# A symmetric sum T + T' built by ScalarE block copies and VectorE's 32x32 transposition instead of fp32 products on TensorE

## The chip, the cores and the metric

The kernel runs on one core of one Trainium2 chip. The metric is the device time of one execution in microseconds (us), start to end. Three runs of the kernel before took 540.26, 541.14 and 541.62 us; the median is 541.14 us. TensorE is called PE below (its weight load PEld), VectorE DVE, ScalarE ACT, GpSimd POOL, and SyncE's queue, which issues the DMAs, SP.

## The reference

The inputs are 128 graphs of 64 nodes with 512 features, one shared 64x64 adjacency matrix, a bias and four 512x512 weights. Cut to what matters:

```python
# x: (128, 64, 512), adj: (64, 64)
x = _layernorm(x + _L0_gnn_ref(x, adj, adj, bias))        # W = adj * adj;  einsum('bnf,nm->bmf', x, W) + bias
x = _layernorm(x + _L1_gnn_ref(x, adj, W_lang, W_grav, W_V, W_O, gate_logit, log_sigma))

# inside _L1_gnn_ref, for each graph (h is 64 x 512):
z_l = h @ W_lang.T ;  z_g = h @ W_grav.T ;  v = h @ W_V.T
zn  = z_l / max(norm(z_l), 1e-8)
A_l = max(zn @ zn.T, 0) * (1 - eye)                        # similarity
d2  = max(sq + sq.T - 2 * z_g @ z_g.T, 0)                  # squared distance, sq = row norms of z_g
A_g = exp(-d2 / (2 * sigma**2)) * (1 - eye)                # gravity
K   = w_l * row_normalised(A_l * mask) + (1 - w_l) * row_normalised(A_g * mask)
out = (K @ v) @ W_O.T
```

## The kernel before

The 128 graphs go through in 16 groups of 8. A group has four pairs of graphs; the two graphs of a pair lie on the two halves of the 128 partitions (nodes 0 to 63 each), so that a tile of 128 x 512 holds, for each of the 8 graphs, a 64 x 64 matrix of the similarity side and one of the gravity side, side by side.

Setup turns the weights into lower block-triangular factors: W'W is symmetric, so it is written as L + L', with L stored block by block (half of each diagonal block in it). For a group the kernel then needs T = h L h' only, and the full product h (W'W) h' is T + T'. W_V and W_O are multiplied into one matrix M beforehand. Large products are made from fp16 high and low parts, three passes each.

All five engines run programs of their own and meet at semaphores. The order is written out by hand in `iteration` (one for each engine, run for group 0, then in a loop whose body has two groups, then for the last three groups; the last one has no successor). An iteration of group g works on several groups at once: it projects and attends for g and g-1, and prepares the first layer for g+1 and the input scaling for g+2 and g+3. On PE the order of one iteration is: `project` 0 to 2 (the last pass of the third waits for the first-layer data of g+1), `diagonal_blocks`, `mix(nxt, 1)`, `project` 4 to 6, `kernel_t` and `attend` for the group before, `values(0)`, `gram` (which makes T in the PSUM bank `ps_t`), `values(1)`, `values(2)`, `third_norm`, `values(3)`, and then the part around the change:

- ACT's `t_copy` (line 857) copies T from `ps_t` to the SBUF tile `t_sb`.
- POOL's `t_diagonal` (line 1520) multiplies `t_sb` by the identity, DVE's `diagonals` (line 1107) sums the rows of that: the diagonal of T. From it DVE makes the norms (`squared_norms`, line 1111), POOL their inverse roots `rr` (line 1526) and the bias of the exponential (line 1531), and DVE the diagonal matrices `r_sb` (line 1121).
- DVE's `shifted` (line 1116) subtracts the diagonal, row by row, from the gravity side of `t_sb`.
- PE's `symmetrise` (line 636) adds the transposition of `t_sb` to `ps_t`: 16 products of 64 x 64 with the identity in fp32, which the trace shows as 32 MATMUL instructions. `spread` (line 647) then multiplies the mask by `r_sb` into `ps_v`, and `mix(split, 0)` (line 484) begins the first layer for the group after next.
- ACT's `rectify` (line 861) and `exponent` (line 868) read the sum in `ps_t` and write `e_sb`; DVE's `similarities` (line 1128) multiplies the first half by `ps_v`.
- After that ACT's `normalise` (line 890) finishes the output of the group before, four instructions, which wait for `out_shift` (line 1186) on DVE, which waits for POOL's `ln2` (lines 1503 and 1505), which waits for ACT's four `o_squares` (line 885).
- POOL's `x_scale` and `x_back` (lines 1478 and 1482) stand behind `ln2` in POOL's queue. DVE's `x_inverse` (line 1069) waits for `x_back`. `x_low` (line 1486) makes the low parts of the scaled input, 128 x 512, out of two SBUF tiles.
- ACT's `u_high` (line 851) and DVE's `u_low` (line 1091) split the values into parts; DVE's `add_bias` (line 1054, tile `y`) opens the next iteration's work on DVE, `row_factors` (line 1158) and its neighbours follow, and `p_low` (line 1101, tile `p_lo`) is what PE's `project` 5 (line 534) waits for.

Of the kernel before, what the change touches and what calls it, by code (L numbers as in the profile page):

```python
# [29 lines left out]
P = 128  # L30
# [28 lines left out]
def resnorm_graph_kernel(nc, x, adj, bias, w_lang, w_grav, w_v, w_o, gate, log_sigma, out):  # L59
# [20 lines left out]
    with ctx:  # L80
# [30 lines left out]
        e_sb = sb("e_sb", [P, ROWS])  # L111
# [24 lines left out]
        exp_bias = sb("exp_bias", [P, PAIRS])  # L136
        exp_scale = sb("exp_scale", [P, PAIRS])
# [149 lines left out]
        sym_done = sem("sym_done")  # L287
# [3 lines left out]
        exp_bias_ready = sem("exp_bias_ready")  # L291
        relu_ready = sem("relu_ready")
# [25 lines left out]
        spread_clear = sem("spread_clear")  # L318
# [142 lines left out]
        def _(pe):  # L461
# [36 lines left out]
            def project(g, j, first, mixed=None, before=None):  # L498
# [18 lines left out]
                for n, (k, a, b) in enumerate(passes):  # L517
                    if n == len(passes) - 1 and j == 2:
                        pe.wait_ge(ht_turned, g.count(64, 64))
                        if first:  # L520
                            pe.wait_ge(l_turned[0], 160)
                            pe.wait_ge(m_copied, DC)
                        else:
                            pe.wait_ge(relu_ready, g.prev().count(1, 1))
                            pe.wait_ge(exp_ready, g.prev().count(1, 1))
# [42 lines left out]
            def values(g, p, first=False, summed=False):  # L568
# [4 lines left out]
                for n, (k, a, b) in enumerate(passes):  # L573
                    if first and p == 0 and n % 3 == 0:
                        pe.wait_ge(wt_lo, 2 + k + 1)
                    if summed and n == len(passes) - 1:
                        symmetrise_waits(g)
# [40 lines left out]
            def symmetrise_waits(g):  # L618

                pe.wait_ge(t_ready, g.count(1, 1))  # L620
                pe.wait_ge(shifted_ready, g.count(1, 1))

            def symmetrise(g, first):

                for side in range(2):
                    for p in range(PAIRS):
                        if side == 1 and p == PAIRS - 1:
                            pe.wait_ge(r_ready, g.count(1, 1))
                            if first:
                                pe.wait_ge(xbase_ready, 2)  # L630
                            else:
                                pe.wait_ge(sum_ready, g.prev().count(4, 4))
                            pe.sem_inc(spread_clear, 1)
                        for q in range(2):
                            half, at = slice(q * N, (q + 1) * N), p * P + side * N
                            mm = pe.matmul(ps_t[half, at:at + N], t_sb[half, at:at + N], eye2[half, :],  # L636
                                           start=False, stop=True, skip_group_check=True)
                mm.then_inc(sym_done, 1)
# [994 lines left out]
```

## Time and profile before

| | |
|---|---|
| median of 3 runs | 541.14 us (540.26 to 541.62) |
| the profiled execution's own time | 541.22 us |
| its span, first to last instruction | 539.4 us |
| granted PE clock, mean | 0.997 |
| PE busy | 524.1 us, 97% |
| DVE busy | 419.5 us, 78% |
| ACT busy | 387.2 us, 72% |
| POOL busy | 252.4 us, 47% |
| 16 DMA engines, share | 59.3% |

The spans on POOL are rough. Busy shares are means over the whole span. A row of a timeline says when an instruction (or a run of equal ones, x2 and so on) began, how long it lasted, engine, line and operation, what it writes and reads, and in brackets how long its engine had been idle and what ended that. Rows of instructions that follow each other on one engine overlap a little: the next one starts before the one before has ended.

### The profile page before, as it was taken

The page shows a single profiled execution, that of the slowest core. Times are in us where ns is not written, and L with a number is a line of the kernel's source. Part 1 is how long each engine was busy: PE and PEld are TensorE (multiplying, and loading weights), DVE is VectorE, ACT ScalarE, POOL GpSimd, SP SyncE. Part 2 cuts the span into 40 slices and gives each one's busy share as a digit, 9 for nine tenths or more (in the row PEclk, how much of TensorE's full clock was granted, in tenths as well). Part 3 has the DMA queues.
Part 4 walks back from the last instruction along what each step waited for, and adds up shares of the span by engine and source line. Part 5 has one row for each costly group of instructions (what it writes and reads, how often), then busy time and mean ns, then how long its engine had stood idle before and what let it go on. Part 6 is the DMA issues. An engine that isn't in the chain of part 4 may idle for free.

```text
span 539.4 us, 17052 instructions
## 1 busy us (share of the span) xinstructions
PE 524.1 (97%) x6577; PEld 300.2 (56%) x6577; DVE 419.5 (78%) x995; ACT 387.2 (72%) x827; POOL 252.4 (47%) x327
## 2 busy tenths in 40 slices
PE   9998899999999999999999999999999999999994
PEld 7643445646465655655564656556564646556551
DVE  1775759798797969697897969696988979696674
ACT  1677836778777888787887878787888876746463
POOL 0443365646365545647363645556463645424011
PEclk9999999999999999999999999999999999999998
DMA  8964574484756658575646657585746563546204
GB/s 215 284 186 111 120 190 96 128 208 104 212 105 196 144 156 194 165 175 140 188 100 209 122 177 163 165 192 161 174 128 188 109 207 56 153 119 168 79 2 156
DMA packets 100734, 82.85 MB, mean 154 GB/s; under 512 B 73952, under 2 KB 78048, under 8 KB 98656
## 3 DMA queue, kind: packets, MB, share of 16 engines
q1 hardware_dynamic: 100704, 82.44, 59.3%
q8 instruction: 20, 0.33, 0.3%
q14 instruction: 10, 0.08, 0.1%
HBM read 21.27 MB, written 16.78 MB: 71 GB/s over the span
## 4 chain that ended last, share of the span: by engine, by line
PE 78%; DVE 5%; ACT 4%; DMA 4%; POOL 3%; SPq 3%; issue 2%; POOLq 0%; DVEq 0%; ACTq 0%
PE proj L580 20%; PE proj L534 14%; PE ps_k L580 7%; PE ps_t L601 7%; PE proj L546 6%; PE ps_k L534 5%; PE front L484 4%; PE ps_t L636 3%; DMA x_in<-in_x 2%; PE ps_k L546 2%; SPq L376 2%; POOL h_lo L1491 2%; PE front L686 2%; PE ps_v L656 2%; PE ps_t L546 1%
## 5 line engine op out<-in xcount | busy, mean ns | idle before, releaser
L1491 POOL TENSOR_TENSOR h_lo<-y,h_hi 128x512 f16<-128x512 f32 x64 | 75.1, 1194 | 45.0 <-ACT h_hi L840 45.0
L1486 POOL TENSOR_TENSOR x_lo<-x_in,x_hi 128x512 f16<-128x512 f32 x60 | 70.7, 1181 | 53.3 <-ACT x_hi L836 53.1
L580 PE MATMUL proj<-m_hi,ht_lo 128*64 128x512 f16 x384 | 73.4, 379 | 1.0 <-DVE t_sb L1116 1.0
L580 PE MATMUL proj<-m_hi,ht_hi 128*64 128x512 f16 x384 | 73.5, 380 | 0.0
L580 PE MATMUL proj<-m_lo,ht_hi 128*64 128x512 f16 x384 | 73.4, 379 | 0.0
L546 PE MATMUL proj<-ht_turn,l_turn 64*64 64x512 f16 x432 | 70.2, 379 | 0.0
L846 ACT ACTIVATE p_hi<-proj 128x512 f16<-128x512 f32 x96 | 51.5, 594 | 17.8 <-PE proj L546 17.8
L1101 DVE TENSOR_TENSOR p_lo<-proj,p_hi 128x512 f16<-128x512 f32 x96 | 60.2, 682 | 1.7 <-ACT p_hi L846 1.7
L851 ACT ACTIVATE uv<-proj 128x512 f16<-128x512 f32 x48 | 28.7, 597 | 40.6 <-PE proj L580 39.1
L1497 POOL TENSOR_TENSOR ve<-mv,eps_ln 128x2 f32<-128x2 f32 x32 | 7.3, 229 | 105.6 <-DVE mv L1080 105.6
L1091 DVE TENSOR_TENSOR uv<-proj,uv 128x512 f16<-128x512 f32 x48 | 33.1, 689 | 24.5 <-ACT uv L851 24.5
L1054 DVE SCALAR_TENSOR_TENSOR y<-front,xinv,bias_b 128x512 f32<-128x512 f32 x60 | 43.3, 743 | 4.7 <-PE front L484 3.4
L840 ACT ACTIVATE h_hi<-y 128x512 f16<-128x512 f32 x64 | 38.4, 632 | 9.3 <-DVE y L1086 9.0
L830 ACT ACTIVATE x_in<-x_in,xscale 128x512 f32<-128x512 f32 x60 | 43.0, 721 | 2.0 <-POOL xscale L1478 2.0
L890 ACT ACTIVATE o<-o,nmr,rstd 128x512 f32<-128x512 f32 x60 | 44.2, 823 | 0.0
L601 PE MATMUL ps_t<-p_hi,ht_hi 128*64 128x128 f16 x512 | 43.8, 219 | 0.2 <-DVE o L1174 0.2
L601 PE MATMUL ps_t<-p_lo,ht_hi 128*64 128x128 f16 x512 | 43.8, 219 | 0.0
L601 PE MATMUL ps_t<-p_hi,ht_lo 128*64 128x128 f16 x512 | 43.8, 219 | 0.0
L885 ACT ACTIVATE o_square<-o,omean 128x512 bf16<-128x512 f32 x60 | 42.5, 715 | 0.4 <-DVE omean L1182 0.4
L1073 DVE BATCH_NORM_STATS2 stats<-y 128x6 f32<-128x512 f32 x64 | 42.0, 680 | 0.0
L825 ACT ACTIVATE x_square<-x_in 128x512 bf16<-128x512 f32 x60 | 37.3, 633 | 6.0 <-issue 3.7
L534 PE MATMUL proj<-ht_hi,l_lang_lo 128*128 128x512 f16 x96 | 36.4, 379 | 2.1 <-issue 2.1
(275 smaller groups left out, 1662.6 us busy)
## 6 DMA issues: line engine op xcount, KB each, us to landing
x_in<-in_x SPq DMA_DIRECT2D x32, 512.0 KB, 7.2
h<-y SPq DMA_DIRECT2D x16, 1024.0 KB, 5.3
out<-o SPq DMA_DIRECT2D x15, 1024.0 KB, 5.2
ht_turn<-ht_hi SPq DMA_DIRECT2D x16, 192.0 KB, 5.0
ht_turn<-ht_lo SPq DMA_DIRECT2D x16, 192.0 KB, 3.4
ht_turn<-ht_hi SPq DMA_DIRECT2D x16, 128.0 KB, 5.1
ht_turn<-ht_lo SPq DMA_DIRECT2D x16, 128.0 KB, 4.2
w_raw_lang<-in_L_gnn_W_lang SPq DMA_DIRECT2D x4, 256.0 KB, 3.4
```

What stands on the lines that cost most here:

```text
L534: pe.matmul(unit_bank[j][:, :], a[s][:, blk(k, c), :], b[g.parity][:, k, :], start=(n == 0), stop=False, skip_group_check=True)
L546: return pe.matmul(unit_bank[4 * side + c][cols, :], w, x, start=start, stop=True, skip_group_check=True)
L580: mm = pe.matmul(value_bank[p][q * N:(q + 1) * N, :], a[g.parity][:, k, rows:rows + N], b[:, k, :], start=(n == 0), stop=(n == len(passes) ...
L601: mm = pe.matmul(ps_t[q * N:(q + 1) * N, p * P:(p + 1) * P], t[g.parity][:, c, b * N:(b + 1) * N], a[:, c, b, :, :].rearrange("p s n -> p ...
L830: act.activation(x_in[g.parity][:, p, :], x_in[g.parity][:, p, :], ACT.Copy, scale=xscale[g.parity][:, 0:1]).then_inc(xscaled_ready, 1)
L846: act.activation(p_hi[:, j % 4, :, j // 4, :], by_batch(unit_bank[j]), ACT.Copy).then_inc(phi_ready, 1)
L885: act.activation(o_square[:, p, :], o[:, p, :], ACT.Square, scale=D ** -0.5, bias=omean[:, p:p + 1], accum_out=ovar[:, p:p + 1]).then_inc( ...
L890: act.activation(o[:, p, :], o[:, p, :], ACT.Identity, scale=rstd2[:, p:p + 1], bias=nmr2[:, p:p + 1]).then_inc(out_ready, 1)
L1054: dve.scalar_tensor_tensor(out=y[:, MIXED[p], :], in0=front[p % 2][:, :], scalar=xinv[g.parity][:, 0:1], in1=bias_b[:, :], op0=ALU.mult, o ...
L1101: dve.tensor_tensor(p_lo[:, j % 4, :, j // 4, :], by_batch(unit_bank[j]), p_hi[:, j % 4, :, j // 4, :], ALU.subtract).then_inc(plo_ready, 1)
L1486: pool.tensor_tensor(x_lo[:, p, :], x_in[g.parity][:, p, :], x_hi[:, p, :], ALU.subtract).then_inc(xlo_ready, 1)
L1491: pool.tensor_tensor(h_lo[:, MIXED[n], :], y[:, MIXED[n], :], h_hi[:, MIXED[n], :], ALU.subtract).then_inc(hlo_ready, 1)
```

## The change

T + T' is no longer made by PE in `ps_t`, but in SBUF, in the new tile `s_sb`. DVE's transposition turns each block of 32 x 32 by itself, so the 64 x 64 matrices first need their off-diagonal blocks swapped. ACT does that: `keep_blocks` copies all of `t_sb` (after the shift) to `z_sb`, and `swap_blocks` overwrites the off-diagonal blocks with four instructions on 32 partitions and 256 columns each. Then DVE turns `z_sb` into `s_sb` (`turned`) and adds `t_sb` (`symmetric_sums`). The products of `symmetrise` are gone; PE keeps only the waits that `spread` needs. `rectify` on ACT is gone, its maximum with zero goes into DVE's `similarities`; the four exponentials with a bias each become one without, since the subtraction of the diagonal from both sides comes out of the shifted sum itself (POOL's `distance_bias` is gone). `e_sb` is now half as wide.

The order on ACT, DVE and POOL changes with it. On ACT `keep_blocks` stands ahead of `u_high(1)`, `swap_blocks` ahead of `u_high(2)`, the last two `o_squares` behind `u_high(2)`, and `x_high(3)` behind `exponent`. On DVE `shifted` stands ahead of `squared_norms`, `diagonal_matrices` ahead of `u_low(1)`, `similarities` ahead of `u_low(3)`, and `out_shift` at the end.

```diff
+            def keep_blocks(g):
+                act.wait_ge(shifted_ready, g.count(1, 1))
+                act.activation(z_sb[:, :], t_sb[:, :], ACT.Copy).then_inc(z_ready, 1)
+            def swap_blocks(g):
+                act.wait_ge(z_ready, g.count(5, 1))
+                halves = [tile[:, :].rearrange("p (b c j) -> p c b j", b=GB, c=2) for tile in (z_sb, t_sb)]
+                for q in range(2):
+                    for c in range(2):
+                        rows, others = (slice(q * N + i * 32, q * N + i * 32 + 32) for i in (c, 1 - c))
+                        act.activation(halves[0][rows, 1 - c, :, :], halves[1][others, c, :, :], ACT.Copy).then_inc(z_ready, 1)
...
             def shifted(g):
+                dve.wait_ge(diag_ready, g.count(1, 1))
                 dve.tensor_tensor(of_side(t_sb, 1), of_side(t_sb, 1), over_columns(small_of_side(diag, 1), PAIRS),
                                   ALU.subtract).then_inc(shifted_ready, 1)
+            def turned(g):
+                dve.wait_ge(z_ready, g.count(5, 5))
+                dve.transpose(out=s_sb[:, :], in_=z_sb[:, :]).then_inc(turned_ready, 1)
+            def symmetric_sums(g):
+                dve.wait_ge(turned_ready, g.count(1, 1))
+                dve.tensor_tensor(s_sb[:, :], s_sb[:, :], t_sb[:, :], ALU.add).then_inc(s_ready, 1)
...
-                dve.tensor_tensor(of_side(a_sb, 0), of_side(e_sb, 0), by_slot(ps_v), ALU.mult).then_inc(sim_ready, 1)
+                dve.scalar_tensor_tensor(out=of_side(a_sb, 0), in0=of_side(s_sb, 0), scalar=0.0, in1=by_slot(ps_v),
+                                         op0=ALU.max, op1=ALU.mult).then_inc(sim_ready, 1)
...
-                for p in range(PAIRS):
-                    at = slice(p * P + N, p * P + P)
-                    exp = act.activation(e_sb[:, at], ps_t[:, at], ACT.Exp, scale=cexp[:, 0:1], bias=exp_bias[:, p:p + 1])
-                exp.then_inc(exp_ready, 1)
+                act.wait_ge(s_ready, g.count(1, 1))
+                act.activation(by_slot(e_sb), of_side(s_sb, 1), ACT.Exp, scale=cexp[:, 0:1]).then_inc(exp_ready, 1)
```

DVE, from the diagonal of T to the end of an iteration with `x_inverse` in it (`xinv`), before. `uv` is what `u_low` writes, `a_sb` the similarities, `nmr` what `out_shift` writes:

```order
L1107 TENSOR_REDUCE diag<-t_diag 128x8 [waits tdiag_ready]
L1111 TENSOR_SCALAR nsq<-diag,eps_nsq 128x4 [waits diag_ready]
L1116 TENSOR_TENSOR t_sb<-t_sb,diag 128x4x64
L1091 TENSOR_TENSOR uv<-proj,uv 128x512 [waits uhi_ready]
L1121 TENSOR_TENSOR r_sb<-eye,rr 128x256 [waits rr_ready]
L1063 ISA
L1064 TENSOR_SCALAR xbase<-front 128x1 [waits xnorm_done]
L1186 SCALAR_TENSOR_TENSOR nmr<-omean,rstd 128x4 [waits rstd2_ready]
L1091 TENSOR_TENSOR uv<-proj,uv 128x512 [waits uhi_ready]
L1069 RECIPROCAL xinv<-xback 128x1 [waits xback_ready]
L1091 TENSOR_TENSOR uv<-proj,uv 128x512 [waits uhi_ready]
L1128 TENSOR_TENSOR a_sb<-e_sb,ps_v 128x4x64 [waits spread_done,relu_ready]
```

And the same place after the change (lines are those of the changed kernel):

```order
L1122 TENSOR_TENSOR r_sb<-eye,rr 128x256 [waits rr_ready]
L1081 TENSOR_TENSOR uv<-proj,uv 128x512 [waits uhi_ready]
L1112 ISA
L1113 STREAM_TRANSPOSE s_sb<-z_sb 128x512 [waits z_ready]
L1118 TENSOR_TENSOR s_sb<-s_sb,t_sb 128x512 [waits turned_ready]
L1053 ISA
L1054 TENSOR_SCALAR xbase<-front 128x1 [waits xnorm_done]
L1081 TENSOR_TENSOR uv<-proj,uv 128x512 [waits uhi_ready]
L1059 RECIPROCAL xinv<-xback 128x1 [waits xback_ready]
L1129 SCALAR_TENSOR_TENSOR a_sb<-s_sb,ps_v 128x4x64 [waits spread_done,s_ready]
L1081 TENSOR_TENSOR uv<-proj,uv 128x512 [waits uhi_ready]
L1188 SCALAR_TENSOR_TENSOR nmr<-omean,rstd 128x4 [waits rstd2_ready]
```

Two instructions came in ahead of `xbase`, `nmr` went from the middle to the end, and the last multiplication changed places with the last `uv`.

ACT, from the copy of T on, before. `o_square` are the squares of the output, `x_hi` the high parts of the input, `e_sb` the rectified part and the exponentials, `o` the normalised output:

```order
L857 ACTIVATE t_sb<-ps_t 128x512 [waits sim_ready,gram_done]
L851 ACTIVATE uv<-ps_k 128x512 [waits proj_done]
L885 ACTIVATE o_square,ovar<-o,omean 128x512 [waits omean_ready] x2
L851 ACTIVATE uv<-proj 128x512 [waits proj_done]
L885 ACTIVATE o_square,ovar<-o,omean 128x512 [waits omean_ready] x2
L851 ACTIVATE uv<-proj 128x512 [waits proj_done]
L836 ACTIVATE x_hi<-x_in 128x512 [waits xscaled_ready,l0_done]
L851 ACTIVATE uv<-proj 128x512 [waits proj_done]
L861 ACTIVATE e_sb<-ps_t 128x4x64 [waits sym_done]
L868 ACTIVATE e_sb<-ps_t,exp_bias,cexp 128x64 [waits exp_bias_ready,sym_done]
L868 ACTIVATE e_sb<-ps_t,exp_bias,cexp 128x64 x3
L890 ACTIVATE o<-o,nmr,rstd 128x512 [waits nmr2_ready] x4
```

And after:

```order
L833 ACTIVATE uv<-ps_k 128x512 [waits proj_done]
L873 ACTIVATE o_square,ovar<-o,omean 128x512 [waits omean_ready] x2
L844 ACTIVATE z_sb<-t_sb 128x512 [waits shifted_ready]
L833 ACTIVATE uv<-proj 128x512 [waits proj_done]
L853 ACTIVATE z_sb<-t_sb 32x8x32 [waits z_ready]
L853 ACTIVATE z_sb<-t_sb 32x8x32 x3
L833 ACTIVATE uv<-proj 128x512 [waits proj_done]
L873 ACTIVATE o_square,ovar<-o,omean 128x512 [waits omean_ready] x2
L833 ACTIVATE uv<-proj 128x512 [waits proj_done]
L857 ACTIVATE e_sb<-s_sb,cexp 128x256 [waits s_ready]
L818 ACTIVATE x_hi<-x_in 128x512 [waits xscaled_ready,l0_done]
L878 ACTIVATE o<-o,nmr,rstd 128x512 [waits nmr2_ready] x4
```

Five copies now stand ahead of the second pair of `o_square`, and the second pair has moved behind the third `uv`.

## Rows read from the trace of the kernel before

**Rows 1.** Windows: us from the span's start, then busy time by engine.
```profile
98.31:457.80 359.49, 359.13 (x4826) 206.98 (x4824) 302.18 (x697) 283.05 (x605) 190.95 (x241) 1.00 0.62 159
```

**Rows 2.** Chain that ended last, around one symmetric sum: start us, us, what.
```profile
316.07 1.08 PE ps_t L636 x32
318.23 3.99 PE proj L534 x18
```

**Rows 3.** Timeline of ACT, one iteration from the copy of T; the last row is earlier.
```profile
308.31 0.60 ACT L857 ACTIVATE t_sb<-ps_t 128x512 f32<-128x512 f32 x1 [0.94 <-PE ps_t L601]
310.90 0.60 ACT L851 ACTIVATE uv<-proj 128x512 f16<-128x512 f32 x1
311.39 0.71 ACT L885 ACTIVATE o_square<-o,omean 128x512 bf16<-128x512 f32 x1
...
312.71 0.19 ACT L885 ACTIVATION_READ_ACCUMULATOR o_square<-o,omean 128x1 f32 x1
313.49 0.60 ACT L851 ACTIVATE uv<-proj 128x512 f16<-128x512 f32 x1 [0.59 <-PE proj L580]
...
317.19 0.38 ACT L861 ACTIVATE e_sb<-ps_t 128x256 f32<-128x256 f32 x1 [0.49 <-PE ps_t L636]
317.47 1.29 ACT L868 ACTIVATE e_sb<-ps_t,exp_bias,cexp 128x64 f32<-128x64 f32 x4
318.63 2.93 ACT L890 ACTIVATE o<-o,nmr,rstd 128x512 f32<-128x512 f32 x4
...
297.46 1.16 ACT L840 ACTIVATE h_hi<-y 128x512 f16<-128x512 f32 x2
```

**Rows 4.** Timeline of POOL in the same iteration.
```profile
308.98 1.27 POOL L1520 TENSOR_TENSOR t_diag<-t_sb,eye 128x512 f32<-128x512 f32 x1 [0.38 <-ACT t_sb L857]
...
314.86 0.19 POOL L1482 TENSOR_TENSOR xback<-xscale,wscale 128x1 f32<-128x1 f32 x1
...
322.91 1.16 POOL L1486 TENSOR_TENSOR x_lo<-x_in,x_hi 128x512 f16<-128x512 f32 x1 [0.24 <-ACT x_hi L836]
```

**Rows 5.** Timeline of DVE in the same iteration.
```profile
310.28 0.69 DVE L1107 TENSOR_REDUCE diag<-t_diag 128x8 f32<-128x512 f32 x1
...
311.14 0.42 DVE L1116 TENSOR_TENSOR t_sb<-t_sb,diag 128x256 f32<-128x256 f32 x1
...
318.58 1.41 DVE L1054 SCALAR_TENSOR_TENSOR y<-front,xinv,bias_b 128x512 f32<-128x512 f32 x2 [0.47 <-PE front L484]
...
323.30 0.79 DVE L1158 TENSOR_TENSOR cfac<-dinv,rk 128x8 f32<-128x8 f32 x1
...
325.98 1.88 DVE L1101 TENSOR_TENSOR p_lo<-proj,p_hi 128x512 f16<-128x512 f32 x3
```

**Rows 6.** Timeline of an earlier iteration, DVE, then PE, then ACT.
```profile
108.68 1.41 DVE L1054 SCALAR_TENSOR_TENSOR y<-front,xinv,bias_b 128x512 f32<-128x512 f32 x2 [0.56 <-DMA h<-y]
...
112.97 1.13 DVE L1149 TENSOR_SCALAR degm<-degr 128x8 f32<-128x8 f32 x1
...
114.37 0.17 DVE L1158 TENSOR_TENSOR cfac<-dinv,rk 128x8 f32<-128x8 f32 x1
...
116.43 1.88 DVE L1101 TENSOR_TENSOR p_lo<-proj,p_hi 128x512 f16<-128x512 f32 x3
...
117.17 0.39 PE L534 MATMUL proj<-ht_hi,l_grav_hi 128*128 128x512 f16 x1 [0.19 <-DVE p_lo L1101]
...
128.57 0.60 ACT L857 ACTIVATE t_sb<-ps_t 128x512 f32<-128x512 f32 x1 [0.88 <-PE ps_t L601]
```

**Rows 7.** Costliest groups of instructions: busy us, mean ns of one.
```profile
L1091 DVE TENSOR_TENSOR uv<-proj,uv 128x512 f16<-128x512 f32 x48 | 33.1, 689 | 24.5 <-ACT uv L851 24.5
```

**Rows 8.** Timelines of the first group (PE) and of the last (DVE).
```profile
74.86 0.41 PE L580 MATMUL proj<-m_hi,ht_lo 128*64 128x512 f16 x2 [1.05 <-DVE t_sb L1116]
...
524.32 0.42 DVE L1166 TENSOR_TENSOR ks_sb<-c_sb 128x256 f32<-128x256 f32 x1
```

**Rows 9.** Chain that ended last, near its end.
```profile
525.59 0.61 PE ps_v L656 x16
```

More of the change, by code:

```diff
@@ L566, in diagonal_blocks, with values @@
                 mm.then_inc(proj_done, 2)
-            def values(g, p, first=False, summed=False):
+            def values(g, p, first=False, spread_next=False):
                 pe.wait_ge(plo_ready, g.count(8, 5 + p))
@@ L575, in values @@
                         pe.wait_ge(wt_lo, 2 + k + 1)
-                    if summed and n == len(passes) - 1:
-                        symmetrise_waits(g)
+                    if spread_next and n == len(passes) - 1:
+                        spread_waits(g, first)
                     for q in range(2):
@@ L616, in last_gram, with spread_waits @@
                 mm.then_inc(gram_done, 1)
[L618 to L625, printed above, removed]
-                    for p in range(PAIRS):
[L627 to L638, printed above, removed]
+            def spread_waits(g, first=False):
+                pe.wait_ge(r_ready, g.count(1, 1))
+                if first:
+                    pe.wait_ge(xbase_ready, 2)
+                else:
+                    pe.wait_ge(sum_ready, g.prev().count(4, 4))
             def spread(g, mixed=None, third=None):
@@ L752, in iteration @@
                         third_norm(g, third, first)
-                    values(g, 3, summed=True)
-                    symmetrise(g, first)
+                    values(g, 3, first, spread_next=True)
                     spread(g, split, third)
@@ L760, in iteration @@
                     last_residual(g, 1)
-                    symmetrise_waits(g)
-                    symmetrise(g, first)
+                    spread_waits(g)
                     spread(g)
@@ L963, in iteration @@
                         o_squares(before, 1)
+                    keep_blocks(g)
                     u_high(g, 1)
+                    swap_blocks(g)
+                    u_high(g, 2)
                     if has_prev:
@@ L1345, in iteration @@
                     diagonals(g)
+                    shifted(g)
                     squared_norms(g)
-                    shifted(g)
                     if first:
                         u_low(g, 0)
+                    diagonal_matrices(g)
                     u_low(g, 1)
-                    diagonal_matrices(g)
+                    turned(g)
+                    symmetric_sums(g)
                     if has_square:
                         x_base(third, x_norm_bank)
-                    if has_prev:
-                        out_shift(before)
                     u_low(g, 2)
@@ L1358, in iteration @@
                         x_inverse(third)
+                    similarities(g)
                     u_low(g, 3)
-                    similarities(g)
+                    if has_prev:
+                        out_shift(before)
                 else:
@@ L1572, in iteration @@
                 inverse_norm(g)
-                distance_bias(g, first)
                 norm_factors(g, first)
```

52 lines of the change are left out of this document (19 added, 33 removed).

## The prediction

> **What bounds the kernel now.** I read the windows first. Between the second and the fourteenth copy of T, PE is busy for 359.13 of 359.49 us [rows 1]: twelve iterations of 29.96 us each (29.90 in all but the first two), with PE without a gap. The chain that ended last shows the same inside one iteration: product after product, with the 32 instructions of the symmetric sum among them for 1.08 us [rows 2]. Taken alone that says that what goes from PE comes off the time: 16 groups by 1.08 us are 17.3 us.
>
> Then I read the timelines of the other engines, to see how far behind PE they are. Two things are to be seen. First, DVE is not idle in any useful sense: the first `p_lo` of an iteration starts at 325.98, which is 17.67 us after the copy of T at 308.31 [rows 3, 5], and the product that needs it stands right behind it. In an earlier iteration, where DVE began `y` late at 108.68, the product already waits 0.19 us for `p_lo` [rows 6]. So the ring "copy of T, DVE's work, `p_lo`, product, next copy of T" is as long as PE's own sequence, to within 0.3 us. Second, that ring holds a collision: POOL's `x_lo` starts at 322.91, and DVE's `cfac` takes 0.79 us in that time and ends with it, against 0.17 us elsewhere [rows 4 to 6]; in the earlier iteration it is `degm` that takes 1.13 us.
>
> **The change part by part.** All times below count from the start of the copy of T, 308.31.
>
> *PE* loses 1.08 us in each group. `spread` and `mix` move up by that; the wait for `r_sb` is met early. If DVE kept pace, an iteration would take 29.90 - 1.08 = 28.82 us.
>
> *Diagonal and shift.* POOL's `t_diag` ends at 1.94, DVE's row sum runs 1.97 to 2.66 [rows 4, 5], and the shift, now directly behind it, takes 0.42 [rows 5]: it ends at 3.12.
>
> *ACT's copies.* ACT has finished its first two squares by then and waits for the shift. `keep_blocks` is 512 columns out of SBUF; two such instructions take 1.16 us, 0.63 and 0.53 of it for the further one [rows 3], so the next may start at 3.16 + 0.53 = 3.69. `u_high(1)`, 0.49 from start to start (310.90 to 311.39 [rows 3]), gives 4.18. The trace shows no copy of 256 columns between SBUF tiles. Lower bound: 0.28 from start to start, as for 256 columns out of PSUM (317.19 to 317.47 [rows 3]); upper bound: 0.53, as for 512 columns out of SBUF. I take 0.31, near the lower, since 512 columns out of SBUF cost only 0.04 more than out of PSUM. Four are 1.24 (1.1 to 2.1): ACT is free at 5.42.
>
> The Trainium skill (ScalarE: Activation LUTs, What ACT_TABLE_LOAD costs) gives 186 ns + 0.833 ns a column for an ACTIVATE with immediate scale and bias, less about 93 ns of overlap: an estimate of 0.31 us each, so the sum would be the same; for 512 columns the trace agrees with it (0.63 us against 0.61). It speaks against four small copies, as more than half of each is fixed.
>
> *The squares.* This is the step that I hold to be decisive. `u_high(2)` can start at 5.42 (its values are there at 5.18 [rows 3]), the second pair of squares at 5.91. The pair takes 1.51 from the start at 311.39 to the end of the last read at 312.90 [rows 3]; it ends at 7.42, against 4.59 before. POOL's queue behind it is `ln2`, `x_scale`, `x_back`: from 312.90 to 315.05 [rows 3, 4], 2.15 us. So `xback` is there at 9.57; before it was there at 6.74, long ahead of DVE's next `y` at 10.27 [rows 5].
>
> *DVE.* The transposition starts at 5.5. The trace has none. Lower bound 0.42, the 256-column operation [rows 5]; upper bound 1.27, POOL's 512-column one [rows 4]; I take 0.69, as for other 512-column operations of DVE [rows 7]. With the sum (0.69), `xbase` and `uv` it is done by 7.8, and DVE stands at `x_inverse` until 9.57. So both new DVE instructions are hidden under that wait; the transposition would have to take well over 2 us to count. Behind the waiting instruction stand, in this order, `similarities`, `u_low(3)`, `out_shift` and all of the next iteration. The reciprocal, one of 0.42, one of 0.69 and the small `nmr`, overlapped, are some 1.25 us: DVE begins `y` at 10.85, against 10.27 before, 0.6 later. PE has the mixed rows ready at 318.23 - 1.08, at 8.84.
>
> *To `p_lo`.* From `y` to the first `p_lo` it is 7.40 with a collision of 0.62 (325.98 - 318.58), and 7.75 with one of 0.96 (116.43 - 108.68) [rows 5, 6]. ACT's four outputs wait for `out_shift` now and begin at 10.9 instead of 10.32, and POOL's `x_lo` follows 4.28 after them (322.91 - 318.63 [rows 3, 4]), at 15.2. DVE is then 4.3 us past the start of `y`, as in the earlier iteration (112.97 - 108.68), so the full collision stays: 10.85 + 7.75 = 18.6.
>
> *To the next copy of T.* With PE waiting for `p_lo`, 128.57 - 116.43 = 12.14 [rows 6]. An iteration takes 30.7 us instead of 29.9. PE then waits about 1.9 us in each, more than it saved.
>
> *The sum.* Twelve iterations have `x_inverse` and run from a copy of T to the next inside rows 1: 12 x 30.7 = 368.4 against 359.5, +8.9. The first group: PE's wait of 1.05 for the shift [rows 8] falls away in part, but `xbase` comes behind the transposition and DVE enters the next iteration about 2 us later, where the collision has less to hit: +1.1, from 0 to 2. The last three groups have no `x_inverse`: two stretches win the full 1.08 each, and the last only about 0.5, as its `kernel_t` on PE starts at 525.59 and `ks_sb` (done at 524.74 [rows 8, 9]) would be the later one: -2.6. Together +7.4. The profiled execution took 541.22, 0.08 above the median: 541.2 + 7.4 = 548.6, rounded to 548.
>
> The second rule that bears on this is the port. The Trainium skill (SBUF — State Buffer, Who interferes with whom) says that a DVE instruction with two SBUF inputs, or in a two-port mode, and a POOL instruction block each other, the one that starts first keeping the port. The trace agrees: `cfac` ends with `x_lo` (0.79 against 0.17 us). By the rule the new sum of two SBUF tiles could collide as well; POOL has nothing of size between 5 and 7.4.
>
> **The rivals.**
>
> *PE's saving shows in full.* For it: rows 1, PE without a gap. Against it: `p_lo` already holds PE where DVE is 0.3 us late. 541.2 - 17.1 = 524. Only if `x_inverse` doesn't wait, which would need ACT's copies to be nearly free.
>
> *No change.* The ring comes out at 29.9 to 30.1: ACT's copies at the lower bound or below (on 32 partitions of 128) take 0.3 off, and `x_lo` collides with less than 0.96. 12 x 30.05 = 360.6, with the ends -1.5: 541.2 + 1.1 - 1.5 = 541. I give it 11 in 100.
>
> *Faster, by the port.* `x_lo` comes 0.6 later than before. If at that moment DVE holds the port, or is in an instruction with one input and gets past `norm_rows` first, POOL waits instead of DVE, and the 0.96 us come back: `p_lo` at 17.6, an iteration of 29.75, 12 x 29.75 = 357.0, and 541.2 - 2.5 - 1.5 = 537. It decides from a ring below 29.95. For it: the collision lands on different instructions in rows 5 and 6. Against it: it found one to hit in both, the row of small operations is long, and everything that moves `x_lo` moves DVE with it. With the full saving above, 12 in 100.
>
> *Slow transposition.* It has 4.07 us from 5.5 to 9.57, less 1.5 for the sum, `xbase` and `uv`. Above 2.5 us, every further us costs 12 us: 3.3 us would give 558. No row speaks for it; 4 in 100. The Trainium skill (VectorE: DVE Perf Modes, The three transpose paths) has 311 ns for 128x128 in bf16; an estimate from it for 512 columns, one cycle each, is 0.7 us, which would leave it hidden.
>
> **How the numbers follow.** The forecast has 73 in 100. Its own range: a ring of 30.3 to 31.1 (copies at 0.28 or at 0.53; the collision 0.6 or 1.1) gives 543.5 to 553.5. About 0.3% is what a measurement of this kernel can tell from no change, 1.6 us here. Slower by more: 0.77 (the forecast and the slow transposition); within: 0.11; faster: 0.12. The range of 540 to 553 takes in "no change" and leaves out the faster cases and the slowest.
>
> **What would show it.** In the changed profile: DVE's `x_inverse` preceded by some 1.8 us of idle time that POOL's `xback` ends; `y` starting 10.8 to 10.9 after the copy of T; PE idle 1.5 to 2 us before `project` 5 with `p_lo` as the releaser, twelve times; copies of T 30.7 apart in the middle and 28.8 apart after the fourteenth. PE busy would fall by some 17 us while the span grows. It is wrong if the copies of T come less than 30 us apart, if the transposition takes over 2 us, or if the swap copies take well under 0.28.

## The result, and the profile after

The changed kernel takes 560.54 us (median of 4 runs, 559.6 to 562.94) against 541.38 beside it (4 runs): ratio 1.0355, 95% interval 1.0322 to 1.0389. The forecast was 548, with 540 to 553 as its range. The sign was right, the size was not.

In the profiled execution (561.13 us, span 559.3) PE is busy for 517.7 us, 6.4 less than before, in a span 19.9 longer. The windows between the second and the fourteenth copy of T, and then to the fifteenth (us, then busy by engine as in [rows 1]):

```profile
103.52:476.67 373.15, 353.34 (x4442) 196.83 (x4440) 311.21 (x721) 295.52 (x617) 188.86 (x229) 1.00 0.61 154
476.67:507.57 30.90, 29.28 (x370) 15.81 (x368) 25.93 (x58) 18.51 (x38) 12.02 (x15) 1.00 0.48 125
```

Before, PE had no gap there [rows 1]; now 19.8 of 373.15 us are empty at an unchanged clock. One iteration on four engines, ACT, then POOL, DVE and PE (columns as in [rows 3]):

```profile
321.14 0.60 ACT L839 ACTIVATE t_sb<-ps_t 128x512 f32<-128x512 f32 x1 [0.83 <-PE ps_t L599]
...
324.31 0.63 ACT L844 ACTIVATE z_sb<-t_sb 128x512 f32<-128x512 f32 x1 [0.68 <-DVE t_sb L1107]
324.85 0.58 ACT L833 ACTIVATE uv<-proj 128x512 f16<-128x512 f32 x1
325.45 1.73 ACT L853 ACTIVATE z_sb<-t_sb 32x256 f32<-32x256 f32 x4
327.21 0.60 ACT L833 ACTIVATE uv<-proj 128x512 f16<-128x512 f32 x1
327.83 0.72 ACT L873 ACTIVATE o_square<-o,omean 128x512 bf16<-128x512 f32 x1
...
329.43 0.20 POOL L1506 TENSOR_TENSOR ve<-ovar,eps_ln 128x4 f32<-128x4 f32 x1 [3.40 <-ACT o_square L873]
...
331.31 0.19 POOL L1485 TENSOR_TENSOR xback<-xscale,wscale 128x1 f32<-128x1 f32 x1
...
337.03 1.16 POOL L1489 TENSOR_TENSOR x_lo<-x_in,x_hi 128x512 f16<-128x512 f32 x1 [0.31 <-ACT x_hi L818]
...
327.21 0.71 DVE L1113 STREAM_TRANSPOSE s_sb<-z_sb 128x512 f32<-128x512 f32 x1 [0.65 <-ACT z_sb L853]
...
331.54 0.16 DVE L1059 RECIPROCAL xinv<-xback 128x1 f32<-128x1 f32 x1 [2.22 <-POOL xback L1485]
...
332.63 1.40 DVE L1044 SCALAR_TENSOR_TENSOR y<-front,xinv,bias_b 128x512 f32<-128x512 f32 x2
...
337.35 0.86 DVE L1160 TENSOR_TENSOR cfac<-dinv,rk 128x8 f32<-128x8 f32 x1
...
340.09 1.88 DVE L1091 TENSOR_TENSOR p_lo<-proj,p_hi 128x512 f16<-128x512 f32 x3
...
340.83 0.39 PE L532 MATMUL proj<-ht_hi,l_grav_hi 128*128 128x512 f16 x1 [1.59 <-DVE p_lo L1091]
```

Read it downwards. `keep_blocks` waits for the shift. The four swap copies end 6.0 us after the start of the copy of T. The first instruction of `ln2` (tile `ve`) waits 3.40 us on POOL for the last square, and `xback` ends at 10.36. DVE has made transposition and sum long before and stands idle 2.22 us for `x_back`. `y` starts 11.49 after the copy of T, against 10.27 in [rows 5], and the first `p_lo` 18.95 against 17.67. PE stands still 1.59 us for that `p_lo`. The next copy of T is at 352.23, 31.09 on.

Where the 19.9 us went, by the distances between copies of T in both profiles:

| stretch | before | after | difference | forecast |
|---|---|---|---|---|
| start to first | 66.90 | 67.27 | +0.37 | 0 |
| first to second | 31.41 | 36.25 | +4.84 | +1.1 |
| second to fourteenth, 12 iterations | 359.49 | 373.15 | +13.66 | +8.9 |
| fourteenth to fifteenth | 29.86 | 30.90 | +1.04 | -1.08 |
| fifteenth to sixteenth | 26.30 | 25.60 | -0.70 | -1.08 |
| sixteenth to end | 25.44 | 26.13 | +0.69 | -0.5 |

### The profile page after: what moved, and what is told of

Its sections match the earlier page's. It is cut to its first block, busy times and chain, and to the rows that moved or that the text cites. A ratio compares the mean times of both kernels' runs of the same rounds, so it can differ in the third digit from the quotient of the medians.

```text
span 559.3 us, 16033 instructions
## 1 busy us (share of the span) xinstructions
PE 517.7 (93%) x6065; PEld 287.0 (51%) x6065; DVE 434.8 (78%) x1026; ACT 404.0 (72%) x843; POOL 249.9 (45%) x311
## 4 chain that ended last, share of the span: by engine, by line
PE 30%; DVE 25%; issue 13%; POOL 12%; ACT 9%; DMA 5%; SPq 5%; DVEq 1%; POOLq 0%; ACTq 0%
PE ps_t L599 6%; PE proj L532 6%; PE ps_k L578 6%; DVE stats L1063 4%; DVE p_lo L1091 3%; PE proj L544 3%; POOL t_diag L1523 3%; DVE y L1076 3%; POOL rstd L1508 2%; ACT z_sb L853 2%; POOL h_lo L1494 2%; SPq L375 2%; PE ps_k L544 2%; DVE y L1044 2%; DMA o<-in_L_gnn_W_O 2%
## 5 line engine op out<-in xcount | busy, mean ns | idle before, releaser
L818 ACT ACTIVATE x_hi<-x_in 128x512 f16<-128x512 f32 x60 | 37.3, 628 | 2.2 <-PE front L483 1.4
L532 PE MATMUL proj<-ht_hi,l_grav_hi 128*128 128x512 f16 x48 | 18.3, 382 | 21.7 <-DVE p_lo L1091 21.7
```

The source lines that it names most:

```text
L532: pe.matmul(unit_bank[j][:, :], a[s][:, blk(k, c), :], b[g.parity][:, k, :], start=(n == 0), stop=False, skip_group_check=True)
```

## The experiments

Eighteen kernels. Below, "ring" is the distance between copies of T in the middle of a profile (the mean of ten; 29.90 before, 31.10 after), and the "first interval" is the one from the first copy of T to the second. Times are medians. The ratio in brackets is to runs of the kernel before that were made beside the experiment, with its 95% interval.

### Which queue holds x_back

**base_early**, from after:
```
-  turned(g); symmetric_sums(g); x_base(third, ...)
+  x_base(third, ...); turned(g); symmetric_sums(g)
```


> The changed kernel with x_base ahead of the transposition on DVE. Theory of the queue (DVE stands at x_inverse for x_back, which stands behind ln2 and so behind ACT's late squares on POOL): nothing changes in the twelve iterations, 31.09 us each, as x_scale stays behind ln2; in the first group PE's wait of 1.97 us for xbase goes. 558.5 us, 2 below the changed kernel. Rival (xbase itself, behind the transposition, is what holds x_scale and so x_inverse): the twelve iterations get shorter too, by about 1 us each, 547.

560.2 us (ratio 1.0316, 1.0255 to 1.0377), ring 31.10, wait for `x_back` unchanged; the first interval is 34.02 instead of 36.25. So `xbase` isn't what is late in the ring, but it is in the first group. The expected 558.5 lies within the four runs (556.82 to 561.62).

**scale_early**, from base_early, on POOL:
```
-  ln2(before); x_scale(third); x_back(third)
+  x_scale(third); x_back(third); ln2(before)
```


> As base_early, and on POOL x_scale and x_back ahead of ln2. Theory of the queue: DVE no longer waits at x_inverse; y starts when out_shift has its rstd, about 9.75 us after the copy of T instead of 11.49, an iteration takes 29.35, and the kernel some 537.5 us. Rival (DVE's own work, the two new instructions of 0.7 each, sets the ring): x_inverse's wait only moves to the next semaphore, 31 us an iteration, 558.

546.56 us (1.0100, 1.0039 to 1.0161), ring 30.01, no wait for `x_back` left. The mechanism of the forecast, `x_back` behind squares and `ln2`, is confirmed: its removal gives back 13.6 us. But 537.5 and a ring of 29.35 were expected: a second bound lies right behind the first.

**squares_early**, from after, on ACT:
```
-  keep_blocks; u_high 1; swap_blocks; u_high 2; o_squares 2, 3; u_high 3
+  o_squares 2, 3; keep_blocks; u_high 1; swap_blocks; u_high 2, 3
```


> The changed kernel with all four squares ahead of the copies on ACT. Theory of the queue: ln2 and x_back come earlier, but the copies and the transposition about 1 us later, and now xbase behind the transposition holds x_scale; y starts at 10.75 instead of 11.49, 30.35 us an iteration, 551.5 us. If only ACT's total work counted, nothing would change: 560.5.

552.01 us (1.0191, 1.0139 to 1.0244), ring 30.24: as expected, with 0.3 us of the wait for `x_back` left.

### What the new instructions cost

**turn_twice**, from after:
```
+  dve.transpose(out=spare, in_=z_sb)
   dve.transpose(out=s_sb, in_=z_sb)
```


> The kernel after, with the 32x32 transposition made twice on VectorE, first into a tile that nobody reads. It prices 0.7 us more of VectorE's work between the swap copies and the sum. Theory (in twelve iterations the copies on ScalarE, ln2 and x_back on GpSimd set when x_inverse may run, and VectorE waits 2.2 us for x_back): nothing in the twelve steady iterations, still 31.1 us, the wait for x_back down from 2.2 to 1.5; 0.7 us in the first group, where TensorE waits for xbase, and 0.7 us near the end: 561 to 562.5 us. Rival (VectorE's work is on the ring): 0.7 us in each iteration, 31.8, and 570 us.

561.89 us (1.0357, 1.0323 to 1.0391), as expected; ring 31.09 with the wait for `x_back` at 1.6, first interval 37.07 (+0.82). The transposition of 128x512 fp32 takes 0.71 us and is hidden.

**swap_full**, from after:
```
-  act.activation(z[rows, 1 - c], t[others, c], ACT.Copy)
+  act.activation((z if q == 0 else spare)[:, 1 - c], t[:, c], ACT.Copy)
```


> The kernel after, with the four swap copies of ScalarE reading and writing all 128 partitions instead of 32 each, 256 columns in the same pattern, so that none of them changes partitions; two write a tile that nobody reads, so its T' is wrong. Theory (a copy whose partitions start elsewhere than its neighbour's begins only when that one has ended, and so do the u_high and o_square behind them): 0.31 us each instead of 0.43, the next u_high and square 0.1 earlier too, 0.6 to 0.8 us less from the copy of T to x_back, ring 30.3 to 30.5 us instead of 31.09, 550 to 554 us. Rival (a strided copy of 256 columns takes 0.43 us wherever it starts): no change, ring 31.1 and 560 us.

552.66 us (1.0200, 1.0166 to 1.0234), ring 30.28, both as expected. (This kernel leaves half of the swap out, so its values are wrong.) ACT's timeline in it:

```profile
319.26 0.63 ACT L845 ACTIVATE z_sb<-t_sb 128x512 f32<-128x512 f32 x1 [0.68 <-DVE t_sb L1107]
319.80 0.58 ACT L834 ACTIVATE uv<-proj 128x512 f16<-128x512 f32 x1
320.27 0.71 ACT L853 ACTIVATE z_sb<-t_sb 128x256 f32<-128x256 f32 x2
320.89 0.71 ACT L853 ACTIVATE spare<-t_sb 128x256 f32<-128x256 f32 x2
321.50 0.58 ACT L834 ACTIVATE uv<-proj 128x512 f16<-128x512 f32 x1
321.98 0.71 ACT L873 ACTIVATE o_square<-o,omean 128x512 bf16<-128x512 f32 x1
```

Four copies take 1.23 us from start to start, 0.31 each, as the forecast had it; in the changed kernel four copies of a quarter of the partitions take 1.76 (325.45 to 327.21), 0.44 each. A single copy lasts about as long in both (0.40 and 0.41). What is lost is the overlap: each copy starts only when the one ahead has ended. Both `u_high` beside the copies lose it too (0.60 and 0.62 to the next start, instead of 0.47 and 0.48). Together that is 0.82 us of the ring.

The edit changes three things at once: the number of partitions, the partition on which a copy starts against its neighbour, and that against its own input. The traces speak against the first. The square behind `u_high(2)` has all 128 partitions, as that `u_high` has, and still doesn't overlap it; but `u_high` reads PSUM, so that this square is the first instruction after the copies that reads SBUF. In combo, below, two `u_high` follow the copies: they overlap each other (1.08 us for both), and the square again begins only behind their end. This fits an instruction that is held when it reads or writes SBUF from another first partition than the last one that did. No run separates the starts from the shift between a copy's own input and output.

**few_products**, from before:
```
   for side, p in the symmetric sum:
+      if side == 0 or p < PAIRS - 1: continue
```


> The kernel before, with 2 of the 16 products of the symmetric sum left (the sum is left out for the other blocks): what PE's saving is worth by itself. Theory of the ring (DVE from the copy of T to the first p_lo is nearly as long as PE): an iteration falls from 29.90 to about 29.2, not to 28.9; 530 us. If PE alone bounds the kernel before: 16 x 0.95, 526 us.

533.28 us (0.9833, 0.9783 to 0.9882), 3 us over the expected 530, with a ring of 29.22, as the ring theory had it. 14 of the 16 products are gone (this kernel leaves most of the sum out), with nothing put in their place, and an iteration is 0.68 us shorter. In its profile `symmetrise` takes 0.11 us on PE from its start to that of the next product, against 0.93 before. So 0.82 is saved, and 0.12 of it goes in front of the product that needs `p_lo`: it starts 0.34 us behind the one ahead instead of 0.22, just after `p_lo` has ended. The profile shows no idle time there, as PE's busy time runs on to the modelled ends of its products.

### The first group

**first_diag**, from after, on POOL in the first iteration:
```
-  x_low 0, 1, 2; t_diagonal; inverse_norm; norm_factors
+  t_diagonal; x_low 0; inverse_norm; norm_factors; x_low 1, 2
```


> The kernel after, with t_diagonal of the first group ahead of the three x_low on GpSimd (two of these go behind rr and rk). Theory (the first group lost 4.5 us because TensorE, no longer busy with the products, waited 2.5 us for the diagonal matrices, which wait for rr, nsq, diag and GpSimd's t_diag, and then 2.0 us for xbase behind the transposition): the interval from the first copy of T to the second falls from 36.25 to 31.5 to 33 us, the twelve behind it stay at 31.1, 556 to 557.5 us. Rival (something else sets the first group, as front or p_lo): the interval stays above 35 and the time at 560.

556.16 us (1.0259, 1.0217 to 1.0302), as expected; first interval 31.89, but the second 32.22 instead of 31.09. What PE waited for in after, first group:

```profile
76.71 0.41 PE L578 MATMUL proj<-m_hi,ht_lo 128*64 128x512 f16 x2 [2.52 <-DVE r_sb L1122]
79.66 0.66 PE L631 MATMUL ps_v<-r_sb,w_spread 64*64 64x256 f32 x1 [1.97 <-DVE xbase L1054]
```

The 2.52 are gone, of the 1.97 there are 1.7 left.

**before_diag**, the same edit in the kernel before:

> The kernel before with t_diagonal of the first group ahead of the three x_low, as first_diag did with the kernel after. Theory (the first group waits for GpSimd's t_diag in both): TensorE waited 1.05 us for the shift and 0.16 for xbase there, so 1.2 us less in the first interval (31.41 to 30.2) and 540 us, a difference at the edge of what the comparison can tell. Rival (the x_low moved back come late for the mixing and take it back): 541 or more.

541.51 us (0.9996, 0.9983 to 1.0009), first interval 31.49: a miss. PE's waits for shift and `xbase` went, and waits of 1.4 us for `ht_turn` and 0.8 for `p_lo` came.

### What holds the ring once x_back is early

**combo**, from after: the edits of base_early, scale_early and first_diag, and
```
-  keep_blocks; u_high 1; swap_blocks; u_high 2      (u_low 1 ahead of turned)
+  keep_blocks; swap_blocks; u_high 1; u_high 2      (u_low 1 behind the sum)
```


> The kernel after with four moves: x_base ahead of the transposition, x_scale and x_back ahead of ln2, t_diagonal ahead of the x_low in the first group, and the four swap copies ahead of u_high(1), with u_low(1) behind the sum. Theory (the whole ring hangs on the order, not on the transposition; with scale_early's order the ring was 30.07 us, and VectorE waited 0.6 us in it for the swap copies): ring 29.4 to 29.9 us, first interval 32 us, 536 to 541 us, at or under the kernel before. Rival (u_high(1) now comes late for TensorE, or the h<-y transfer that y waits for already sets the ring): ring 30.1 or more and 543 to 546 us.

546.82 us (1.0095, 1.0048 to 1.0141), ring 30.03, by turns 29.78 and 30.39: near the rival's numbers, but not for its reasons. `y` waits for the transfer in two iterations only. In the others DVE's `nmr` starts 9.6 us after the copy of T, 0.04 behind the end of POOL's `rstd`, whose `ln2` has waited 2.00 us for the last square.

**combo_twice**, combo with the edit of turn_twice:

> The kernel of combo with the transposition made twice on VectorE, as turn_twice did with the kernel after. Theory (in combo no wait for x_back is left, so VectorE's own work from the copy of T to p_lo sets the ring, and the transposition lies on it): 0.6 us in each of twelve iterations, ring 30.7 us on the mean, 554 to 556 us, where the same edit in the kernel after cost 0 to 1.5. Rival (combo's ring is set by the h<-y transfer, by TensorE or by ScalarE's copies): ring at 30.1, 547 to 549 us.

548.03 us (1.0121, 1.0097 to 1.0145), ring 30.39. 0.36 us an iteration for an instruction of 0.6: neither theory. The whole time is only 1.2 us longer, as the third interval (30.37 for 33.29) and the one from the fourteenth to the fifteenth copy of T (28.93 for 31.31) are shorter here.

**sum_pool**, combo with the sum on POOL:
```
-  symmetric_sums(g)                                  (VectorE)
+  pool.wait_ge(turned_ready, ...); pool.tensor_tensor(s_sb, s_sb, t_sb, ALU.add)   behind x_back
```


> The kernel of combo with the symmetric sum made by GpSimd behind x_back, where it waits 2 us for the squares, and no longer by VectorE (the last group's stays on VectorE). Theory (VectorE's work sets the ring): 0.6 us less of it in each of twelve iterations, ring 29.4 to 29.6 us, near the 29.2 that TensorE needed in few_products, 538 to 541 us, at the kernel before or just under it. Rivals: GpSimd takes 1.2 us and more for the sum, similarities and the exponentials wait for it and give half of it back (29.8, 543 us); or y waits for the h<-y transfer instead (30.0, 546 us).

545.93 us (1.0077, 1.0052 to 1.0103), ring 30.03, not moved at all: a miss. `nmr` starts 9.6 us after the copy of T as in combo, behind the same `rstd` and the same squares, with DVE's sum or without it. **combo_sq** and **sum_pool_sq** are combo and sum_pool with squares_early's order:

> The kernel of combo with all four o_squares of ScalarE ahead of keep_blocks. In combo and sum_pool the operation that VectorE takes last ahead of y is nmr of out_shift, which starts 0.04 us behind GpSimd's rstd, and that waits for the fourth o_square: 9.6 us behind the copy of T in both, whether VectorE has the sum or not, and that is why sum_pool's expectation missed. With the squares early rstd is no wait any more, and the copies for the transposition come 0.4 us later. Theory (two chains of nearly one length, VectorE's own with transposition and sum, and the squares with rstd): with VectorE's sum left in, its own chain takes over at the same length, ring 29.9 to 30.2 us, 545 to 548 us. Rival (the squares alone set combo's ring): 29.4 to 29.6 and 538 to 541 us.

> The kernel of sum_pool with all four o_squares of ScalarE ahead of keep_blocks: both chains of combo_sq shortened at once. Theory (two chains of one length): y 9.1 to 9.3 us behind the copy of T, 9.8 where the loop's branch falls ahead of it, ring 29.3 to 29.6 us, close to the 29.2 of few_products, 537 to 541 us, as fast as the kernel before or up to 4 us faster. Rival (y waits for the h<-y transfer, or for TensorE's mixing, whatever is taken away on the three other engines): ring 29.8 or more and 543 us or more.

546.62 (1.0083, 1.0056 to 1.0111) and 546.71 us (1.0098, 1.0081 to 1.0116), rings 30.23 and 30.24: combo_sq as expected, sum_pool_sq at its rival's numbers. With 0.6 us less on DVE there is no difference. The reason stands in sum_pool_sq's timelines, POOL, then DVE:

```profile
319.80 1.02 POOL L1507 TENSOR_TENSOR rstd<-ve,minus_half 128x4 f32<-128x4 f32 x1
320.83 1.16 POOL L1488 TENSOR_TENSOR x_lo<-x_in,x_hi 128x512 f16<-128x512 f32 x1
...
320.10 0.68 DVE L1081 TENSOR_TENSOR uv<-proj,uv 128x512 f16<-128x512 f32 x1
320.86 1.15 DVE L1188 SCALAR_TENSOR_TENSOR nmr<-omean,rstd 128x4 f32<-128x4 f32 x1
321.93 1.40 DVE L1044 SCALAR_TENSOR_TENSOR y<-front,xinv,bias_b 128x512 f32<-128x512 f32 x2
```

`nmr`, four columns wide, takes 0.15 us in after. Here it starts 0.03 us behind `x_lo` and ends with it, and `y` stands behind it. In combo_sq `nmr` takes 0.96 beside an `x_lo` that began 0.2 earlier, in combo_twice 1.13. With less work DVE only met `x_lo` earlier in its length: its end set `y`. (In scale_early, combo and sum_pool `nmr` is short, 0.16. There `degm`, 0.17 elsewhere, takes 1.02 us beside the next `x_lo`.)

**port_wait**, from after, and **port_clear** (from combo_sq) and **port_clear_pool** (from sum_pool_sq), on POOL:
```
+  pool.wait_ge(deg_ready, ...)     # cfac made; all three kernels
   x_low(split, 0)
   ...
+  pool.wait_ge(nmr2_ready, ...)    # nmr made; the last two
   x_low(split, 3)
```


> The kernel after, with GpSimd's x_low(split, 0) waiting until VectorE has made cfac. In after x_lo begins at 337.03 and lasts 1.16 us, and cfac (128x8), begun 0.3 us later, takes 0.86 us instead of 0.17, which puts p_lo off by 0.69. Theory (a small operation of VectorE stands still until the x_lo beside it ends): cfac 0.17, ring 31.09 - 0.69 = 30.4 us, 551 to 553 us. Rival (the time only moves on to c_sb, ks_sb or p_lo, or the later x_lo holds TensorE's mixing): 31.1 and 560 us.

562.64 us (1.0375, 1.0349 to 1.0402), ring 31.23: the rival, the time only moves on. DVE in it:

```profile
339.03 0.17 DVE L1160 TENSOR_TENSOR cfac<-dinv,rk 128x8 f32<-128x8 f32 x1
339.12 1.84 DVE L1076 TENSOR_SCALAR y<-y,mv,rstd 128x512 f32<-128x512 f32 x2
340.87 0.68 DVE L1164 TENSOR_TENSOR c_sb<-a_sb,cfac 128x512 f32<-128x512 f32 x1
```

`cfac` is down from 0.86 to 0.17, and the two `norm_rows` behind it are up from 0.99 to 1.84: the block moved by one instruction.

> The kernel of combo_sq (VectorE still makes the sum) with the wait of port_wait and a second one: x_low(split, 3) waits for nmr. In combo_sq and combo_twice rstd releases nmr on VectorE and x_lo on GpSimd at the same moment, x_lo begins 0.04 us earlier, and nmr takes 1.13 to 1.15 us instead of 0.16, with y behind it. Theory (two such collisions, 1.0 and 0.7 us, kept the ring of all reordered kernels at 30.1 to 30.2, whatever was taken from VectorE or ScalarE): ring down to what TensorE needs, 29.2 to 29.6 us, 536 to 540 us. Rival (VectorE's transposition and sum still bound it): ring 29.8 or more, 543 us or more.

538.95 us (10 runs; 0.9961, 0.9944 to 0.9978), ring 29.56: 0.4% faster than the kernel before, as expected. `nmr` takes 0.15 again. As `cfac`'s block only moved on, the 0.67 come from the wait for `nmr`. (The expectation says that `rstd` releases both in combo_sq; there it is ACT's `x_hi` that releases `x_lo`.)

> The kernel of sum_pool_sq (the sum on GpSimd) with the same two waits of x_low. Theory: VectorE has 0.6 us less than in port_clear; where TensorE bounds that one at 29.2 to 29.4 us, this brings nothing more, 535 to 539 us and at most 1 us from port_clear; where VectorE bounds it, this one is 6 to 7 us faster. Rival (GpSimd, with the sum and its waits, is late with x_lo for TensorE): slower than port_clear by 3 us or more.

543.54 us (12 runs; 1.0022, 0.9994 to 1.0050), ring 29.91, by turns 29.71 and 30.20: 4.6 us slower than port_clear, though DVE has less to do. Its `y` follows an idle time of 0.71 or 0.23 us that no instruction ends:

```profile
318.65 1.41 DVE L1044 SCALAR_TENSOR_TENSOR y<-front,xinv,bias_b 128x512 f32<-128x512 f32 x2 [0.71 <-issue]
```

In every second iteration the end of the loop's body lies at that place. scale_early, combo and sum_pool have this idle time, port_clear hardly has it; why, no run tells. So the rival had the size, and its reason (`x_lo` late for PE) is not shown.

**sides_wait** (from after) and **sides_clear** (from port_clear):
```
+  pool.wait_ge(ks_ready, ...)      # ks_sb made, in place of the wait for cfac
   x_low(split, 0)
```


> The kernel after, with GpSimd's x_low(split, 0) waiting until VectorE has made ks_sb, and not only cfac as in port_wait. There cfac fell from 0.86 to 0.17 us, but the two norm_rows behind it (y<-y, from SBUF to SBUF) rose from 0.99 to 1.84 beside the same x_lo, so that ring and time did not move (31.23, 562.6). Theory (x_lo holds up VectorE's work between SBUF tiles, small or large, and not p_lo, which reads PSUM: beside the later x_lo it takes 0.6 each as ever): cfac 0.17, norm_rows 0.99, p_lo 0.7 earlier, ring 30.4 us, 551 to 554 us. Rival (p_lo or the second x_lo now pays it): ring 31.1 and 560 us or more.

557.42 us (1.0307, 1.0260 to 1.0354), ring 30.68 where 30.4 was expected. `cfac` takes 0.17 and `norm_rows` 1.00, `p_lo` starts 0.7 earlier in the iteration, and beside `x_lo` it takes its usual 0.6 from one start to the next; but part of the gain goes in DVE's new wait of up to 0.7 us for `p_hi`, and the time is 3 us over the range expected.

> The kernel of port_clear with x_low(split, 0) behind ks_sb instead of cfac. Theory: norm_rows 0.99 instead of 1.84, p_lo up to 0.85 earlier, and TensorE, 236.6 of 240 us busy in port_clear, becomes the bound: ring 29.2 to 29.3 instead of 29.57, 534 to 537 us, under the kernel before by 1%. Rival (x_lo now comes late for GpSimd's h_lo or TensorE's mixing, or the stall at the loop's branch that scale_early, combo and port_clear_pool show comes back with 0.7 us in every second iteration): ring 29.6 or more, 539 us or more.

532.51 us (6 runs, 529.49 to 534.07; 0.9828, 0.9789 to 0.9868), ring 29.07, 8.5 us under the kernel before and a little better than expected. PE, DVE, ACT, POOL in the window 200 to 440:

```profile
200.00:440.00 240.00, 239.91 (x3054) 135.27 (x3050) 210.84 (x495) 205.29 (x428) 129.66 (x156) 1.00 0.65 166
```

PE is without a gap again, with 0.83 us less in each iteration (29.2 and 28.97 by turns). This is what the change brings in this order, with the transposition and the sum on the engines where the change put them. The new order and the waits were not run without the change; in the kernel before PE is busy for all 240.00 us of the same window, so that they had no gap to close there.

## Why the prediction was wrong

Right were the direction, the decisive step and its chain: ACT's copies push the squares, these push `ln2` and `x_back`, DVE waits (1.8 us forecast, 2.22 measured), `y` and `p_lo` come later, and PE loses more than the products cost. The transposition at 0.69 (0.71) and hidden, `keep_blocks` ready for its successor at 3.69 (3.71), and 12.14 from `p_lo` to the next copy of T (12.14) held too. The failed step is the size of some terms of the sum, that of the swap copies and those at both ends of the kernel above all:

- **The swap copies, 0.31 each: 0.44, and the instructions behind them lose their overlap.** `xback` came at 10.36 instead of 9.57. swap_full shows the whole of it, 0.82 us of each iteration, 552.66 us for 560.54. The upper bound 0.53 held the value; the choice between the bounds, by columns alone, was the error, and the rival "no change" even set the copies of 32 partitions below the lower one. The remark that more than half of each small copy is fixed does not fit the forecast's own 0.31 either: with 0.53 for 512 columns, an estimate of the fixed part of it is 0.09. Only without the overlap, at 0.44, is it half.
- **From `y` to `p_lo`, 7.75 for a full collision: 7.46.** `x_lo` lengthened `cfac` by 0.69, where the forecast had 0.96. This error of 0.29, and 0.15 less from `xback` to `y` (1.13 for 1.28), partly covered the first, so the ring was missed by 0.4 (31.10 for 30.7), 4.8 us in twelve iterations.
- **The first group, +1.1: +4.84.** The forecast looked at DVE's entry into the next iteration. Missed was PE: without the products it came to `spread` about 2 us earlier and waited 2.52 us for `r_sb`, which was ready no sooner than before (9.39 us after the copy of T, 9.34 before), and then 1.97 for `xbase`. base_early takes 2.2 off the interval, first_diag 4.4 (with 1.1 given back in the next one).
- **Fourteenth to fifteenth, -1.08: +1.04.** `y` waited 1.39 us for the transfer from `y` to `h`, and `ks_sb` took 1.26 beside `h_lo`:

```profile
487.81 1.41 DVE L1044 SCALAR_TENSOR_TENSOR y<-front,xinv,bias_b 128x512 f32<-128x512 f32 x2 [1.39 <-DMA h<-y]
...
494.25 1.26 DVE L1168 TENSOR_TENSOR ks_sb<-c_sb 128x256 f32<-128x256 f32 x1
```

  In first_diag neither is there (`ks_sb` 0.42) and the stretch takes 28.93, as it does in scale_early (28.94) and combo_twice (28.93): nearly the forecast 28.8. Twelve other profiles of the changed kernel's family show 30.8 to 31.3, one 29.50. What decides when the transfer lands stays open, and with it the cause of this term.
- **The end, -1.08 and -0.5: -0.70 and +0.69.** At the end `kernel_t` waits 1.0 us for `ks_sb`, a wait that the forecast saw coming and sized smaller. No run was made on this.
- **PE's saving, 1.08 each: 0.93.** The row's 1.08 runs to the modelled end of the last product, beside which the next one already runs. `symmetrise` takes 0.93 to the start of the next product, and where PE has neither products nor a gap an iteration takes 28.97 (sides_clear, every second one), not 28.82. In the changed kernel this made no difference in the ring, as `p_lo` sets it. But PE's busy time fell by 6.4 us and not by the 17 that the forecast named as a sign.

So of the 12.5 us that were missed, 4.8 lie in the twelve iterations and 7.7 around them. The ring of 31.10 lies at the upper end of the forecast's own range for it and would have given about 553; what took the time beyond 553 are the ends. The range was too narrow because it let the ring vary and hardly the ends. (The sum itself came to 548.6, which rounds to 549.)

The "faster, by the port" rival rested on something real that was priced for one collision only. With the order of the last kernels, both collisions and the wait for `x_back` gone, the saving on PE shows: 8.5 us, of some 15 for sixteen times 0.93.

Beside `x_lo`, `nmr` went from 0.15 to 1.15 us, `cfac` from 0.17 to 0.86 and the pair of `norm_rows` from 0.99 to 1.84, while `p_lo`, with one input in PSUM, stayed at 0.6 from one start to the next. The Trainium skill (SBUF — State Buffer, Who interferes with whom) has the rule for this: a DVE instruction with two SBUF inputs contends with a POOL instruction that reads SBUF, and one in a two-port mode contends with POOL; whichever issues first keeps the shared port for its whole length, while DVE instructions with at most one SBUF input outside these modes pass. The runs agree.

## What to carry to other kernels

Work taken from the busiest engine pays only as far as the next ring: follow the moved work through every queue behind it (here ACT's squares, POOL's `ln2`, DVE's `x_inverse`) and put the small instructions that others wait for ahead of the long ones that nobody waits for. When less work on an engine changes nothing, look for an instruction that is longer than its own kind elsewhere in the same trace; here two waits on POOL, with no work removed, were worth 14 us (combo_sq to sides_clear). Price a stretch of its own for the first and the last groups, where the queues stand differently.

## What the runs showed of the hardware

- ACT copies of 32x256 that change their first partition from one to the next take 0.44 us from start to start, copies of 128x256 that all start on the same one 0.31; a copy alone lasts 0.41 and 0.40. Two 128x512 instructions near the copies lose 0.13 and 0.14 us of overlap, one of them only at the first read of SBUF behind them. A copy of a quarter of the partitions isn't shorter.
- A transposition of 32x32 blocks over 128x512 fp32 takes DVE 0.71 us, as long as its sum (0.69).
- A DVE instruction of 4 columns can take 1.15 us: the length of the POOL instruction that began 0.03 us ahead of it. A wait for the short DVE instruction, put ahead of the POOL one, paid here, where POOL had idle time: 538.95 and 532.51 us against 546.62.
- PE's busy time in a profile can hide short waits: in few_products PE is busy for 240.00 of 240.00 us (200 to 440), and the product behind `p_lo` still comes 0.12 us late in nine of ten iterations (0.34 us behind the one ahead instead of 0.22) and 0.18 in the tenth.
